# Keys in five blocks of 128 and one of 110 padded with zeros, in place of six blocks of 125

## The diff under test

The keys' block is 128 in place of 125, and the buffers in which keys are cut into blocks are 768 long in place of 750. The last block holds keys 640 to 749 and 18 columns of zeros, which GpSimd writes once at the start with three memsets; TensorE waits for these ahead of the first V. Loads, copies, exponentials and normalisations write the 750 columns as before. So the V matmuls, the T transposes and the copies of both give 128 partitions in place of 125, and the PV matmuls sum over 128 partitions in place of 125. The number of instructions is otherwise the same.

```diff
--- before.py
+++ after.py
@@ -27,7 +27,8 @@
 H, HD = 4, 128
 FF = 2048
 QT, QR = 2, LQ // 2
-KT, KR = 6, LK // 6
+KT, KR = 6, 128
+LP = KT * KR
 KD, KC = D // 128, DC // 128
 BANK = 512
 CA = 512
@@ -356,10 +357,10 @@
         kv_region = place[0]
         weight("K")
         weight("V")
-        kv_hi = sb("kv_hi", [128, KC, LK], fp32r)
+        kv_hi = sb("kv_hi", [128, KC, LP], fp32r)
         low = place[0]
-        kv_lo = sb("kv_lo", [128, KC, LK], fp32r)
-        kv_raw = sb("kv_raw", [128, KC, LK], at=low)
+        kv_lo = sb("kv_lo", [128, KC, LP], fp32r)
+        kv_raw = sb("kv_raw", [128, KC, LP], at=low)
         kv_region = Region(kv_region, place[0] - kv_region)
         k_region = place[0]
         k_hi = sb("k_hi", [128, H, LK], fp32r)
@@ -378,7 +379,7 @@
         relaid = sb("relaid", [FR, LAST, D + 8], at=place[0])
         q_hi = sb("q_hi", [128, H, LQ], fp32r)
         q_lo = sb("q_lo", [128, H, LQ], fp32r)
-        probs = sb("probs", [QR, 2, QT, LK])
+        probs = sb("probs", [QR, 2, QT, LP])
 
         turned = [sb(n, [128, KT * QT * QR], fp32r) for n in ("turned_hi", "turned_lo")]
         pt_flat = [z[0:KR, :].rearrange("p (t n) -> p t n", t=KT) for z in turned]
@@ -517,6 +518,7 @@
         y_done = sem("y_done")
         y_stored = sem("y_stored")
 
+        pads_set = sem("pads_set")
         block = ctx.enter_context(nc.Block())
 
 
@@ -533,7 +535,7 @@
                 sp.dma_start(w_raw[n][:], weights_d[n].rearrange("(t p) n -> p t n", p=128)).then_inc(w_in[n], 16)
 
             def load_kv(b, k):
-                sp.dma_start(kv_raw[:, k, :], kvT[b, k * 128:(k + 1) * 128, :]).then_inc(kv_in[k], 16)
+                sp.dma_start(kv_raw[:, k, 0:LK], kvT[b, k * 128:(k + 1) * 128, :]).then_inc(kv_in[k], 16)
 
             def load_pieces(m):
                 for p in range(PIECES):
@@ -613,7 +615,7 @@
 
             if n == "kv":
                 engine.wait_ge(kv_hi_done, KC + k + 1)
-                return kv_raw[:, k, :], kv_hi[:, k, :].bitcast(fp32), kv_lo[:, k, :]
+                return kv_raw[:, k, 0:LK], kv_hi[:, k, 0:LK].bitcast(fp32), kv_lo[:, k, 0:LK]
             engine.wait_ge(w_hi_done[n], k + 1)
             return w_raw[n][:, k, :], w_hi[n][:, k, :].bitcast(fp32), w_lo[n][:, k, :]
 
@@ -675,6 +677,9 @@
                 raw, high, low = parts_of(n, k, pool)
                 nc.gpsimd.tensor_tensor(low, raw, high, ALU.subtract).then_inc(lowered_by["gpsimd"], 1)
 
+            for padded in (kv_hi, kv_lo):
+                nc.gpsimd.memset(padded[:, :, LK:LP].bitcast(fp32), 0.0).then_inc(pads_set, 1)
+            nc.gpsimd.memset(probs[:, :, :, LK:LP], 0.0).then_inc(pads_set, 1)
             nc.gpsimd.memset(eps[:], LN_EPS).then_inc(eps_set, 1)
             nc.gpsimd.memset(ones_all[:], 1.0).then_inc(ones_all_set, 1)
             for step in GPSIMD_STEPS:
@@ -701,7 +706,7 @@
 
             def round_kv(b, k):
                 act.wait_ge(kv_in[k], 16 * b + 16)
-                nc.scalar.activation(kv_hi[:, k, :], kv_raw[:, k, :], ACT.Copy).then_inc(kv_hi_done, 1)
+                nc.scalar.activation(kv_hi[:, k, 0:LK], kv_raw[:, k, 0:LK], ACT.Copy).then_inc(kv_hi_done, 1)
 
             def sum_piece(m, p):
                 act.wait_ge(piece_in[p], 16 * m + 16)
@@ -781,13 +786,13 @@
                         _, b, h_, q = step
                         i = head_tile(b, h_, q) - 1
                         act.wait_ge(rinv_done, i + 1)
-                        nc.scalar.activation(probs[:, h_ % 2, q, :], probs[:, h_ % 2, q, :], ACT.Copy, scale=rinv[:, i:i + 1])\
+                        nc.scalar.activation(probs[:, h_ % 2, q, 0:LK], probs[:, h_ % 2, q, 0:LK], ACT.Copy, scale=rinv[:, i:i + 1])\
                             .then_inc(normalised_by["scalar"], 1)
                 slot = slot_of(j)
                 if u[0] == "S":
                     i = head_tile(*u[1:]) - 1
                     act.wait_ge(max_done, i + 1)
-                    nc.scalar.activation(probs[:, u[2] % 2, u[3], :], psum[slot][0:QR, WIDE], ACT.Exp,
+                    nc.scalar.activation(probs[:, u[2] % 2, u[3], 0:LK], psum[slot][0:QR, WIDE], ACT.Exp,
                                          bias=negmax[:, i:i + 1], accum_out=rowsum[:, i:i + 1]).then_inc(exp_done, 1)
                 elif u[0] in SPLIT:
                     src, hi, _, factor = copied(slot, *u)
@@ -930,7 +935,7 @@
             def normalise(b, h_, q):
                 i = head_tile(b, h_, q) - 1
                 dve.wait_ge(rinv_done, i + 1)
-                nc.vector.tensor_scalar(probs[:, h_ % 2, q, :], probs[:, h_ % 2, q, :], rinv[:, i:i + 1], None, ALU.mult)\
+                nc.vector.tensor_scalar(probs[:, h_ % 2, q, 0:LK], probs[:, h_ % 2, q, 0:LK], rinv[:, i:i + 1], None, ALU.mult)\
                     .then_inc(normalised_by["vector"], 1)
 
             def products(slot, i, c):
@@ -995,7 +1000,7 @@
                 nc.vector.tensor_tensor(w_lo["K"][:, k, :], w_raw["K"][:, k, :], w_hi["K"][:, k, :].bitcast(fp32),
                                         ALU.subtract).then_inc(wk_lo_done, 1)
                 dve.wait_ge(kv_hi_done, k + 1)
-                nc.vector.tensor_tensor(kv_lo[:, k, :], kv_raw[:, k, :], kv_hi[:, k, :].bitcast(fp32), ALU.subtract)\
+                nc.vector.tensor_tensor(kv_lo[:, k, 0:LK], kv_raw[:, k, 0:LK], kv_hi[:, k, 0:LK].bitcast(fp32), ALU.subtract)\
                     .then_inc(kv_lo_done, 1)
             for j, u in enumerate(SEQ):
                 slot = slot_of(j)
@@ -1274,6 +1279,8 @@
                 last.then_inc(units_filled, 1)
 
             def wait_operands(kind, b, *a):
+                if (kind, b, *a) == ("V", 0, 0):
+                    pe.wait_ge(pads_set, 3)
                 if kind == "XT":
                     if b == 0 and a[0] == 0:
                         pe.wait_ge(const_in, 16)
```

## What the kernel has to compute

```python
def reference(x, ctx, Wq, Wk, Wv, Wo, bo, w_gate, w_up, w_down):
    # x (16, 224, 512), ctx (16, 750, 384), all float32
    q, k, v = layernorm(x) @ Wq.T, ctx @ Wk.T, ctx @ Wv.T      # split into 4 heads of 128
    attn = softmax(q @ k^T * 128 ** -0.5)                       # (16, 4, 224, 750)
    x = x + merge_heads(attn @ v) @ Wo.T + bo
    # weight_quant: to -1, 0, 1 times the mean of |w|; act_quant: to 8 bits by the row's largest |x|
    g = act_quant(layernorm(x)) @ weight_quant(w_gate).T        # (16, 224, 2048)
    u = act_quant(layernorm(x)) @ weight_quant(w_up).T
    h = square(relu(g)) * u
    return x + act_quant(h) @ weight_quant(w_down).T
```

## Baseline

| | before |
|---|---|
| time, median of 3 | 176.43 us (176.35 to 176.94) |
| span of the profiled execution | 170.5 us (cores 169.1 to 170.5) |
| granted TensorE clock, mean | 1.00 on seven cores, 0.997 on the profiled one |
| TensorE matmul busy | 161.4 us, 95% |
| TensorE weight load busy | 123.6 us, 72% |
| VectorE busy | 134.3 us, 79% |
| ScalarE busy | 130.8 us, 77% |
| GpSimd busy | 4.8 us, 3% |

### Its profile

The page is one execution under the profiler, slowest core; times in us unless marked ns, Lnnn a source line. Parts: engine busy times, 40 slices in busy tenths (PEclk is TensorE's granted clock), DMA queues, the critical chain, the costliest instruction groups (busy, mean ns, idle before and its releaser), DMA issues.

```text
span 170.5 us, 2656 instructions; the slowest of 8 cores (169.1 to 170.5 us)
## 1 busy us (share of the span) xinstructions
PE 161.4 (95%) x997; PEld 123.6 (72%) x997; DVE 134.3 (79%) x262; ACT 130.8 (77%) x193; POOL 4.8 (3%) x9
## 2 busy tenths in 40 slices
PE   6999999989999999999999999789899999999991
PEld 2788888969988999989788779588774344444460
DVE  1562999668999895958599668999889899999931
ACT  4563977889999699999876878697996979998210
POOL 1000000000220000000000001300000000000000
PEclk9999999999999999999999999999999999999998
DMA  5899999996000028982019993000300220273532
GB/s 136 232 297 285 348 338 336 315 243 205 0 0 0 0 73 331 298 270 82 0 21 359 308 292 115 0 0 2 112 0 0 69 42 2 51 153 64 101 127 92
DMA packets 13820, 24.30 MB, mean 143 GB/s; under 512 B 7296, under 2 KB 7936, under 8 KB 12272
## 3 DMA queue, kind: packets, MB, share of 16 engines
q1 hardware_dynamic: 13808, 24.13, 47.6%
HBM read 20.72 MB, written 0.92 MB: 127 GB/s over the span
## 4 chain that ended last, share of the span: by engine, by line
PE 74%; DVE 13%; ACT 7%; issue 3%; DVEq 0%
PE slot L1072 20%; PE slot L1245 6%; PE slot L1214 4%; PE slot L1203 3%; PE slot L1222 3%; PE slot L1342 3%; PE slot L1204 3%; PE slot L1209 3%; PE slot L1122 2%; PE slot L1226 2%; PE slot L1223 2%; PE slot L1192 2%; PE slot L1197 2%; PE slot L1193 2%; PE slot L1262 2%
## 5 line engine op out<-in xcount | busy, mean ns | idle before, releaser
L711 ACT ACTIVATE unused<-arrived 128x2048 int8<-128x2048 f32 x12 | 22.9, 1910 | 0.7 <-DMA arrived<-in_wffn 0.7
L1245 PE MATMUL slot<-gate_cut,xqT 128*128 128x512 bf16 x48 | 18.2, 380 | 0.5 <-DVE h L940 0.3
L1245 PE MATMUL slot<-up_cut,xqT 128*128 128x512 bf16 x48 | 18.2, 379 | 0.0
L1051 DVE TENSOR_TENSOR turned_lo<-slot,turned_hi 125x672 fp32r<-125x672 f32 (+1 forms) x20 | 15.5, 802 | 1.8 <-ACT turned_hi L795 1.7
L790 ACT ACTIVATE probs<-slot,negmax 112x750 f32<-112x750 f32 x16 | 14.1, 883 | 3.2 <-DVE negmax L1038 3.1
L1038 DVE TENSOR_REDUCE negmax<-slot 112x1 f32<-112x750 f32 x16 | 14.5, 927 | 1.0 <-PE slot L1209 0.7
L795 ACT ACTIVATE turned_hi<-slot 125x672 fp32r<-125x672 f32 (+1 forms) x20 | 13.2, 698 | 1.6 <-PE slot L1214 1.3
L1203 PE MATMUL slot<-k_lo,q_hi 128*112 128x512 f32 (+1 forms) x32 | 11.2, 349 | 1.9 <-DVE c_lo L1051 1.1
L1222 PE MATMUL slot<-turned_hi,v_lo 125*128 125x224 f32 x48 | 11.4, 280 | 1.2 <-ACT turned_hi L795 1.2
L1072 PE MATMUL slot<-wV_hi,kv_lo 128*125 128x512 f32 x30 | 12.0, 400 | 0.0
L1214 PE MATMUL slot<-ident,probs 112*125 112x112 f32 x96 | 11.9, 272 | 0.0
(11 more groups left out here) (155 smaller groups left out, 424.2 us busy)
## 6 DMA issues: line engine op xcount, KB each, us to landing
arrived<-in_wffn SPq DMA_DIRECT2D x12, 1024.0 KB, 10.4
kv_raw<-in_kvT SPq DMA_DIRECT2D x4, 375.0 KB, 9.3
wQ_raw<-in_wqT SPq DMA_DIRECT2D x1, 1024.0 KB, 12.1
wO_raw<-in_woT SPq DMA_DIRECT2D x1, 1024.0 KB, 14.5
xln<-in_x SPq DMA_DIRECT2D x2, 448.0 KB, 10.9
x<-in_x SPq DMA_DIRECT2D x2, 448.0 KB, 15.1
wK_raw<-in_wkT SPq DMA_DIRECT2D x3, 256.0 KB, 5.1
wV_raw<-in_wvT SPq DMA_DIRECT2D x3, 256.0 KB, 7.8
```

The costliest lines, as they stand in the source:

```text
L711: nc.scalar.activation(unused[:], arrived[:, p, :], ACT.Abs, accum_out=sums[:, m, p:p + 1])\
L1051: ins = nc.vector.tensor_tensor(lo, src, hi.bitcast(fp32), ALU.subtract)
L1245: last = nc.tensor.matmul(u[:, n * BANK:n * BANK + D], xqT[:, k, tile_rows(b)], side(m, k, a[0]), start=k == 0, stop=k == KD - 1)
```

## Timing with the edit

The kernel now needs 0.57% less time.

The changed kernel takes 175.73 us (median of 16 runs; 175.19 us in the profiled one), the kernel before 176.69 us in its 16 runs on the same occasions. The ratio is 0.9943, 95% interval 0.9923 to 0.9963: 0.57% faster, about 1.0 us. In some runs of either kernel, here two of the changed kernel's (193.33 and 192.71 us), cores of one die were granted a lower clock and the time was 17 to 25 us longer; such runs are in the medians and not in the ratios. The forecast was 175.7 us in a range of 175.0 to 176.5.

The account below looks back on a forecast made before the run. TensorE, busy for all 58 us from 42 to 100 us, was taken to set the end there. Sum: 176.43 - 0.72 (60 transposes) - 0.1 (the other 36) + 0.05 = about 175.7 us, range 175.0 to 176.5.

Parts of the forecast that it names:

- The transposes: TensorE's transposes of the scores: load falls from 189 to 141 ns, each comes 12 ns sooner, 0.72 us for 60.
- V: V projection matmuls: the wider stationary operand costs and gives nothing, its 189 ns load hidden beside matmuls of 512.
- That the gain is handed on: At 100.6 us the chain passes to a VectorE step awaiting the last V, then layer norm, so 0.72 us counts.
- further 0.1 us from the transposes behind 100 us: The other 36 transposes, beside VectorE's and ScalarE's work: perhaps 0.1 us of their gain counts.
- The pads: Three memsets at the start on idle GpSimd: should cost nothing, at most 0.2 us if they delay VectorE's first memsets.
- The other side: Earlier TensorE meets hidden ScalarE and VectorE waits, pad memsets delay the start: 176.8 us; chance of slower 0.07.

## Review

### Why the time was right, and one step was not

All comparisons by parts are at the full clock, against the kernel before on the same chip. The stretches are medians over the eight cores, read from the first starts of each line in the trace (single cores lie up to 0.9 us above the median of the second stretch): from the first V to the first transpose of the scores, and from there to the VectorE step (the layer norm's centring) that waits for the last V.

| kernel | time ratio (95%) | first V to first transpose, us | first transpose to centring, us |
|---|---|---|---|
| the kernel before, timed again | 0.9995 (0.9974 to 1.0016) | 23.9 | 58.5 |
| transposes at 128 columns alone | 0.9964 (0.9942 to 0.9986) | 23.9 | 57.85 |
| V matmuls at 128 columns from multiples of 125 | 1.0006 (0.9992 to 1.002) | 23.9 | 58.55 |
| blocks of 125 that start at multiples of 128 | 0.999 (0.9972 to 1.0008) | 23.9 | 58.65 |
| everything but the transposes' width (127 columns) | 0.9956 (0.9936 to 0.9977) | 23.7 | 58.3 |
| whole change | 0.992 (0.9897 to 0.9944) | 23.6 | 57.6 |
| blocks of 127 | 1.0006 (0.9985 to 1.0027) | 23.9 | 58.5 |

**The main cause is that TensorE does the same instructions faster when the block of keys is exactly 128 wide, in stretches where nothing else sets the pace.** It has two parts. Twelve transposes of the scores take 1.15 us in place of 1.30, which alone gives a ratio of 0.9964. V's matmuls come 227 to 231 ns apart in place of 232 to 233, which without the other gives 0.9956. The intervals of the two ratios overlap, so which is larger is not shown; in the chain up to about 100 us the first is worth 0.67 us and the second 0.49 us, as V's six units together take 24.75 us in place of 25.24.

**The transposes: right.** The forecast was that the weight load of a transpose of the scores falls from 189 to 141 ns and that the transposes then come 12 ns sooner, 0.72 us for the 60 in the full stretch. The load fell to 141 ns and twelve transposes from 1.30 to 1.15 us. With this part alone the first transposes and the centring came 57.66 us apart in place of 58.33, which is 0.67 us, and the kernel took 171.96 us (ratio 0.9964). At 127 columns the load took 191 ns and the gain was gone. That the load sets the transposes' pace is still argued rather than shown: it became 48 ns shorter, the distance between two only 12 ns, from 108 to 96. The Trainium skill ("TensorE: Matmul & The Clock Gate", section "Weight-path perf modes — Fast Weight Load (FWL) and DoubleRow") ties a fast load to a full 128 columns and to types other than FP32. The width agrees with the transposes' 191 ns at 127 and 141 ns at 128; the type does not, since these transposes are of float32. No run shows whether the 141 ns are that mode, and V's loads of 128 columns stayed at 188 ns.

**V: wrong.** The forecast said that the wider stationary operand costs and gives nothing in V, as K already loads 128 columns in 189 ns, hidden beside matmuls of 512. V's loads did get no shorter, 188 ns in place of 185, but its matmuls came closer: two units, 36 matmuls together, took 8.20 us in place of 8.38, 228 ns each in place of 233. With everything changed but the transposes' width the kernel took 171.84 us, ratio 0.9956, which is 0.4 to 1.1 us; the stretches in the table shorten by 0.4 us for it. The step that failed was to judge V's width by its hidden load alone and so to put its term at nothing: it was worth 0.49 us in the chain. The gain takes both sides of the change: blocks 128 wide from multiples of 125 gave units of 18 V matmuls in 4.20 us and a ratio of 1.0006, 125 wide from multiples of 128 gave 4.21 us and 0.999, and 128 wide from multiples of 128 gave 4.09 to 4.15 us. Why full width and place together do it was not shown; and for 128 wide blocks the place of the starts was not told from the length of the rows, 768 against 753.

**That the gain is handed on: right.** The forecast said that TensorE is without a gap up to about 100 us and that the layer norm waits for the last V. For the whole change the stretches in the table shorten by 0.3 and 0.9 us, and the time follows: the ratio of 0.992 is 1.4 us (interval 1.0 to 1.8). The forecast's further 0.1 us from the transposes behind 100 us is below what the runs tell.

**The pads: right.** The three memsets took 0.14 to 0.16 us each on GpSimd, VectorE's first memset started at 0.88 us as before, and the kernel with blocks of 127, which has them too, took 172.34 us beside 172.31 for the kernel before.

**The other side: did not come.** The forecast's way to 176.8 us was that TensorE, being earlier, meets hidden waits. From 42 to 100 us of the changed kernel at the full clock it was busy for the whole 58 us again.

**The size.** The forecast was 175.7 us and the time on record is 175.73, but the agreement has some luck in it. The forecast counted from 176.43 us, the median of 3 runs; all 16 runs of the old kernel put it at 176.69, 0.26 us higher. The measured gain on record is 1.0 us and the forecast one 0.7, since the forecast put V at nothing; the two errors cancel. The ratio on record, 0.9943, was taken where the clock fell to 0.81 in two stretches, one of which holds the V units of the first batch; at the full clock it was 0.992. The intervals overlap, so it stays open whether the gain is smaller at the lower clock.

### What to carry to other kernels

Where TensorE has no gaps, try stationary operands of exactly 128 columns at multiples of 128, and pad the last block with zeros rather than share the remainder out evenly: here the same number of matmuls ran faster, and 127 columns got none of it. Look for it first at short matmuls, whose distance here fell with the load's time, and do not rule out the long ones with a hidden load. Before two profiles are compared, compare the granted clock of each, by stretch; here the faster kernel had the longer span.

### What the runs showed of the hardware that was not expected

- A float32 transpose's weight load is a step and not a slope: 189 ns at 125 columns, 191 at 127, 141 at 128, with the same 112 partitions, and the start of the block does not matter (142 ns from multiples of 125). In the products of V and K a load of 128 columns is not shorter: 188 ns in V and about 189 ns in K, against 185 ns for 125 columns in V.
- At the full clock the V matmuls of 512 columns have loads of 185 to 188 ns in every variant, but the distance between two is 227 to 231 ns only with 128 columns that start at multiples of 128 in rows of 768, and 232 to 234 ns otherwise.
- The changed kernel was granted a mean clock of 0.995 or more on every core on one occasion and 0.81 to 0.82 in two stretches on another; it took 171.06 us in the first case and 175.73 in the second.
